# Graph attention on one core: rows of four slots instead of eight, taken as pairs of tiles, with node numbers and their offsets kept on chip

## The chip, the cores and the metric

The kernel runs on one core of a Trainium2 chip. The metric is the time of one execution on the device in microseconds (us), lower is better. Engines: PE is TensorE, DVE is VectorE, ACT is ScalarE, POOL is GpSimd, SP is SyncE (here it only issues DMAs).

## The reference

A graph has 6250 nodes with 256 numbers each and 200,000 edges (src, dst), in float32. For every edge a score is formed per head (8 heads of 32), a softmax runs over all edges of one src node, and the values of the dst nodes are summed with these weights. A dense part follows for every node. Cut to what matters:

```
qkv = (layernorm(x) @ W_qkv).reshape(nV, N, 3 * H); q, k, v = split(qkv)
scores = einsum('phi,phi->ph', q[src], k[dst]) / sqrt(H)
e = exp(scores - segment_max(scores, src)[src])
w = e / segment_sum(e, src)[src]
att = segment_sum(w[:, :, None] * v[dst], src).reshape(nV, N * H)
pre = layer_norm(att @ W_o + h); out = layer_norm(gelu(pre @ W_i) @ W_out2 + pre)
x = x + out;  x = x + shared_mlp(layernorm(x)) + gated top-2 of 4 experts
```

## The kernel before

Three stages follow each other.

**Order** (`build_order`, to about 507 us). DVE sorts the edges by src in a bitonic sort of 2^18 keys, 2048 per partition. Every node gets pads (keys with the node number but no dst) beside its edges. Rounds 12 to 18 of the sort work in two layouts, xs and ys; PE transposes between them (L328, L336) and ACT copies the result back (L364). In between PE and ACT form q, k and v of all nodes and SP writes them to tables in HBM: `q_rows`, and `kv_rows` with 2 KB per node. The sorted list is cut into rows of SL = 8 slots. Since every node has eight pads, all real edges of a row belong to one node, that of its last slot. 128 rows make a tile, and there are T = 245 tiles. For each row the node number and a flag (first row of its node or not) go to tables in HBM.

**Attention** (`build_attention`, about 507 to 3090 us). A step handles one tile (128 rows by 8 slots = 1024 slots); eight steps are unrolled, in a loop. All engines run the same steps with semaphores between them:

- SP loads the tile's indices, node numbers, first node number (broadcast) and flags from HBM (`tables`, L604 to L610), eight tiles ahead, and then the 128 rows of `q_rows` from the tile's first node on (`window`, L596).
- POOL gathers k and v: one indirect DMA per slot column, eight per tile (L638), 128 indices each, into one of four buffers `kv`. A pad's index is out of bounds, so nothing is moved for it. A buffer is free when the step four before has been weighed.
- PE expands q to rows with a transposed one-hot matrix (L789), after ACT has copied that matrix out of PSUM (L836, `copy_onehot`). DVE multiplies with k (L702) and reduces to scores (L712), then takes the row maximum (L723, L726).
- PE turns the maxima (L800) and the next one-hot matrix (L770); two scans on DVE over the 128 rows (L733, L736) give each row the maximum of its node so far; PE turns it back (L806), DVE subtracts it (L656, in the next step), ACT takes the exponential (L821).
- The products e * v are formed in `ev`: slots 0 to 6 on DVE (L665), slot 7 on ACT (L828, eight activations, one per head). PE sums them per node with the one-hot matrix (L759, two halves of eight matmuls, and L762 for the denominators). In step t it does the second half of tile t-3 and then the first half of tile t-2.
- ACT places the finished sums (`place`, L842 to L850) at a column offset that it loads into a register (L840).

There are two `ev` buffers, so the eighth slot on ACT (L828) waits until the sums of the tile two before it in that order, t-3 in step t, are finished:

```
for j in range(ON_DVE, SL): ...   # after: act.wait_ge(summed, t - 1)
```

What ACT does in a step, in this order, sets when the next expansion of q can begin:

```
copy_fade(*before(i, u)); exponentials(*before(i, u))
place(*before(*before(*before(i, u))))
copy_onehot(t + 1)
```

**Dense** (`build_dense`, 3090 to 4182 us): groups of 250 nodes; PE is busy most of the time. The change does not touch it.

Of the kernel before, what the change touches and what calls it, by code (L numbers as in the profile page):

```python
# [9 lines left out]
class Shape:  # L10


    def __init__(s, nodes, edges, dim, heads):
# [7 lines left out]
        s.SL = 8  # L21

        s.NB = 4
        s.MB = 8
        rows = -(-(edges + s.SL * nodes) // s.SL)
        s.RT = -(-rows // s.P)
        s.ROWS = s.RT * s.P
        s.SLOTS = s.ROWS * s.SL
# [14 lines left out]
def build_order(nc, S, K, x, src, dst, w_qkv):  # L43
# [12 lines left out]
    T0 = P  # L56
    T1 = T - T0
# [4 lines left out]
    assert SL == 8 and 0 < T1 <= P and 0 < S.E - S.WHOLE * P and S.EC + PADS <= L and (S.BLK - 1) % CH == 0  # L62
    with ExitStack() as ctx:  # L63
# [20 lines left out]
        slot = xs[1][:, 0:T * SL].bitcast(I32)  # L84
        node_i = sb("node_i", [P, T], I32)
        node_f = sb("node_f", [P, T], F32)
        node_r = sb("node_r", [P, 2, P], I32)
# [17 lines left out]
        node_ps = pb("node_ps", [P, 2, P], F32)  # L105
# [20 lines left out]
        def x_bit(j):  # L126
            return j if j < 2 else FREE - 1 if j == 2 else j - 1

        def y_bit(j):
            return j - FREE if j >= FREE else FREE - 2  # L130

        def y_end(k):
            return ys[(k - FREE + 1) % 2]
# [44 lines left out]
        def _(dve):  # L178
# [73 lines left out]
            for k in range(FREE + 1, TOP + 1):  # L252
                moves = 8 * (k - FREE - 1)
                for a in range(2):
                    dve.wait_ge(landed, moves + 2 * a + 2)
                    now = 0
                    for j in reversed(range(FREE - 1, k)):
                        compare(ys[now], ys[1 - now], y_bit(j), a * HALF, HALF)
                        now = 1 - now
                    dve.sem_inc(y_done, 1)  # L260
                for a in range(2):
                    dve.wait_ge(landed, moves + 2 * a + 6)
                    now = 0
                    for j in reversed(range(3, FREE - 1)):
                        compare(xs[now], xs[1 - now], x_bit(j), a * HALF, HALF)
                        now = 1 - now
                compare(xs[now], xs[1 - now], x_bit(2), 0, L)
                now = 1 - now
                for a in range(2):
                    compare(xs[now], xs[1 - now], x_bit(1), a * HALF, HALF)  # L270
                    compare(xs[1 - now], xs[now], x_bit(0), a * HALF, HALF)
# [4 lines left out]
                assert now == 0  # L276
# [7 lines left out]
            nc.vector.tensor_single_scalar(node_f[:], node_i[:], float(S.V - 1), ALU.min).then_inc(nodes, 1)  # L284
            dve.wait_ge(nodes_turned, 1)
            nc.vector.tensor_copy(node_r[0:T0, 0, :], node_ps[0:T0, 0, :])
            nc.vector.tensor_copy(node_r[0:T1, 1, :], node_ps[0:T1, 1, :]).then_inc(rows_ok, 1)
# [5 lines left out]
        def _(pe):  # L293
# [29 lines left out]
            def x_to_y(k, a):  # L323
                pe.wait_ge(x_done, 2 * (k - FREE - 1) + a + 1)
                v = xs[0][:].rearrange("p (h b c l) -> p h b c l", h=2, b=2, l=4)
                for b in range(2):
                    for l in range(4):
                        last = nc.tensor.transpose(turn_ps[a][b][:, l, :], v[:, a, b, :, l], K.ident[:])  # L328
                    last.then_inc(turned, 1)

            def y_to_x(k, a):
                pe.wait_ge(y_done, 2 * (k - FREE - 1) + a + 1)
                v = y_end(k)[:].rearrange("p (h b l c) -> p h b l c", h=2, b=2, l=4)
                for b in range(2):
                    for l in range(4):
                        last = nc.tensor.transpose(turn_ps[a][b][:, l, :], v[:, a, b, l, :], K.ident[:])  # L336
# [17 lines left out]
            nc.tensor.transpose(node_ps[0:T0, 0, :], node_f[:, 0:T0], K.ident[:])  # L354
            nc.tensor.transpose(node_ps[0:T1, 1, :], node_f[:, T0:T], K.ident[:]).then_inc(nodes_turned, 1)

        @block.scalar
        def _(act):
            at = [0]

            def land(out, a, b):
                at[0] += 1
                act.wait_ge(turned, at[0])
                nc.scalar.activation(out, turn_ps[a][b][:], ACT.Copy).then_inc(landed, 1)  # L364
# [37 lines left out]
            for k in range(FREE + 1, TOP + 1):  # L402
                y = ys[0][:].rearrange("p (h b l c) -> p h b l c", h=2, b=2, l=4)
                x_ = xs[0][:].rearrange("p (h b c l) -> p h b l c", h=2, b=2, l=4)
                for v in (y, x_):
                    for a in range(2):
                        for b in range(2):
                            land(v[:, a, b], a, b)
                for t in range(projected_after(k - 1), projected_after(k)):
                    project(t)  # L410
            rows = ys[0][:].rearrange("p (t b h l) -> p h b l t", b=2, h=2, l=4)
            for a in range(2):
                for b in range(2):
                    land(rows[:, a, b], a, b)
# [3 lines left out]
        def _(sp):  # L418
# [33 lines left out]
            sp.dma_start(table[0:T0, :], node_r[0:T0, 0, :]).then_inc(nodes_out, 16)  # L452
            sp.dma_start(table[T0:T, :], node_r[0:T1, 1, :]).then_inc(nodes_out, 16)
            sp.wait_ge(slots, 1)
            sp.dma_start(K.slot_table, slot).then_inc(slots_out, 16)
            sp.wait_ge(nodes_out, 48)
# [14 lines left out]
def build_attention(nc, S, K):  # L471

    P, D, H, SL, NB, MB, T = S.P, S.D, S.H, S.SL, S.NB, S.MB, S.RT
    GATHERS = 16 * SL
    ON_DVE = SL - 1
    EARLY = 2
    with ExitStack() as ctx:  # L480
# [9 lines left out]

        idx = sb("idx", [P, MB, SL], I32)
        node = sb("node", [P, MB], I32)
        first_node = sb("first_node", [P, MB], I32)
        flags = sb("flags", [H, MB, P + 1], F32)
        kv = [sb(f"kv{b}", [P, SL, 2 * D], F32) for b in range(NB)]
        q = [sb(f"q{m}", [P, D], F32) for m in range(MB)]
        hotT = sb("hotT", [P, P], F32)
        prod = sb("prod", [P, SL, D], F32)
        ev = [sb(f"ev{k}", [P, SL, D], F32) for k in range(2)]
        local = sb("local", [P, NB], F32)  # L500
        onehot = sb("onehot", [P, NB, P], F32)
        absent = sb("absent", [P, SL], F32)
        raw = sb("raw", [P, SL, H], F32)
# [978 lines left out]
```

## Time and profile before

| | before |
|---|---|
| median of 3 runs | 4183.89 us (4182.64 to 4185.94) |
| profiled execution, its own time | 4183.8 us |
| its span | 4182.0 us |
| mean granted TensorE clock, share of full speed | 0.81 |
| PE, DVE, ACT, POOL busy | 3057.2, 3108.0, 1441.0, 2029.9 us |

The busy time of an engine is that of its instructions; register, semaphore and DMA-issuing instructions do not count. A granted clock of 1.00 is 2.4 GHz and of 0.50 is 1.2 GHz. "Idle before <-X" is how long an engine stood still ahead of an instruction and what released it. Busy PE is not PE at its peak.

### The profile page before, as it was taken

To read this page: it belongs to the slowest core of one execution; us is meant where nothing else is said; L and a number is where in the kernel's file an instruction comes from. 1 tells how busy PE (TensorE), PEld (TensorE's weight loads), DVE (VectorE), ACT (ScalarE), POOL (GpSimd) and SP (SyncE) were. 2 spreads that over 40 slices of the span, in tenths; PEclk is the share of its full clock that TensorE was granted. 3 is DMA by queue.
4 is the path that set the end of the run, shared out by engine and by line. 5 is a ranking of instruction groups with operands and counts; after the bars stand their busy time and mean duration, and the time that the engine had idled before them with its cause. 6 is when DMAs were issued, how large, how long until landed. Compare 5 with 4: busy or idle time off the path is not lost. (4 is left out here: it accounts for less than half of the span.)

```text
span 4182.0 us, 62967 instructions
## 1 busy us (share of the span) xinstructions
PE 3057.2 (73%) x15264; PEld 2475.2 (59%) x15264; DVE 3108.0 (74%) x5803; ACT 1441.0 (34%) x5685; POOL 2029.9 (49%) x2065
## 2 busy tenths in 40 slices
PE   1454367777777777777777777777748999999998
PEld 1443356556665656666666666666636777777776
DVE  9999888888888888888888888888883544444444
ACT  2232233333333333333333433433322222222222
POOL 1000177777777777777777777777720000000000
PEclk9766678888888878888888878888878888888888
DMA  3211266666666666666666666666630000000000
GB/s 106 80 66 40 73 174 175 174 175 175 174 174 174 174 174 175 175 175 175 175 175 174 175 175 174 174 175 175 174 98 13 23 15 22 16 20 20 17 20 10
DMA packets 356503, 504.62 MB, mean 121 GB/s; under 512 B 149002, under 2 KB 224300, under 8 KB 356447
## 3 DMA queue, kind: packets, MB, share of 16 engines
q0 software_dynamic: 156800, 409.93, 34.8%
q1 hardware_dynamic: 199647, 94.03, 8.2%
q8 instruction: 24, 0.39, 0.0%
q14 instruction: 32, 0.26, 0.0%
HBM read 574.37 MB, written 33.39 MB: 145 GB/s over the span
## 5 line engine op out<-in xcount | busy, mean ns | idle before, releaser
L638 POOL DMA_INDIRECT att_kv<-kv_rows,att_idx x1960 | 1958.2, 999 | 598.5 <-issue 582.3
L759 PE MATMUL att_sums_ps<-att_onehot,att_ev 128*128 128x128 f32 x7840 | 1290.5, 332 | 0.0
L759 PEld LDWEIGHTS att_sums_ps<-att_onehot,att_ev 128*128 128x128 f32 x7840 | 1185.6, 239 | 76.1 <-issue 72.5
L702 DVE TENSOR_TENSOR att_prod<-att_kv,att_row_ps 128x2048 f32<-128x2048 f32 x245 | 560.6, 2288 | 392.8 <-DMA att_kv<-kv_rows,att_idx 392.6
L712 DVE TENSOR_REDUCE att_raw<-att_prod 128x64 f32<-128x2048 f32 x245 | 558.6, 2280 | 0.0
L1086 POOL TENSOR_TENSOR mlp_rstd<-mlp_var,mlp_minus_half 125x2 f32<-125x2 f32 x75 | 51.9, 692 | 1002.6 <-DVE mlp_var L1126 1002.6
L665 DVE TENSOR_TENSOR att_ev<-att_kv,att_e_ps 128x512 f32<-128x512 f32 x490 | 527.1, 1076 | 8.9 <-issue 6.3
L828 ACT ACTIVATE att_ev<-att_kv,att_e_act 128x32 f32<-128x32 f32 x1960 | 442.3, 308 | 62.4 <-PE att_sums_ps L762 52.3
L800 PE MATMUL att_maxT_ps<-ident,att_rowmax 128*8 128x128 f32 x245 | 68.9, 281 | 416.5 <-DVE att_rowmax L726 416.2
L821 ACT ACTIVATE att_e_ps<-att_shifted 128x64 f32<-128x64 f32 x245 | 55.8, 228 | 889.0 <-DVE att_shifted L656 889.0
L1155 DVE TENSOR_TENSOR mlp_z<-mlp_yb_ps,mlp_pre 125x512 f32<-125x512 f32 x25 | 17.3, 692 | 383.7 <-PE mlp_yb_ps L1302 383.7
L800 PEld LDWEIGHTS att_maxT_ps<-ident,att_rowmax 128*8 128x8 f32 x245 | 20.5, 84 | 456.0 <-issue 421.3
L1293 PE MATMUL mlp_mm_ps<-mlp_preT,mlp_w_i 128*128 128x250 f32 x800 | 234.1, 464 | 21.8 <-ACT mlp_preT L1386 21.8
L778 PEld LDWEIGHTS att_fade_ps<-att_fade,spreader 8*128 8x128 f32 x980 | 170.8, 244 | 108.4 <-issue 105.7
L1293 PEld LDWEIGHTS mlp_mm_ps<-mlp_preT,mlp_w_i 128*128 128x128 f32 x800 | 192.6, 244 | 63.4 <-issue 26.1
L789 PE MATMUL att_row_ps<-att_q,att_hotT 128*128 128x256 f32 x490 | 209.7, 517 | 16.8 <-issue 10.8
L806 PE MATMUL att_top_ps<-ident,att_top 8*128 8x8 f32 x245 | 50.7, 207 | 232.2 <-DVE att_top L736 232.2
L625 POOL MEMSET att_kv<- 128x4096 f32 x1 | 3.5, 3511 | 424.0 <-POOLq L63 424.0
L806 PEld LDWEIGHTS att_top_ps<-ident,att_top 8*128 8x128 f32 x245 | 35.4, 144 | 276.7 <-issue 276.7
L1302 PE MATMUL mlp_yb_ps<-mlp_w,mlp_inter 128*125 128x256 f32 x800 | 179.2, 382 | 17.3 <-ACT mlp_inter L1396 17.3
L778 PE MATMUL att_fade_ps<-att_fade,spreader 8*128 8x1 f32 x980 | 191.7, 296 | 0.2 <-ACT att_fade L871 0.2
L193 DVE TENSOR_TENSOR order_x<-order_x 128x512 f32<-128x512 f32 (+1 forms) x199 | 176.7, 888 | 9.2 <-ACT order_x L364 0.6
(190 smaller groups left out, 4547.2 us busy)
## 6 DMA issues: line engine op xcount, KB each, us to landing
att_kv<-kv_rows,att_idx POOLq DMA_INDIRECT x1960
att_q<-q_rows SPq DMA_DIRECT2D x245, 128.0 KB, 3.2
kv_rows<-order_qkv SPq DMA_DIRECT2D x48, 256.0 KB, 2.0
mlp_h<-h_rows SPq DMA_DIRECT2D x25, 250.0 KB
mlp_xr<-in_x_dram SPq DMA_DIRECT2D x25, 250.0 KB
out_dram<-mlp_res SPq DMA_DIRECT2D x25, 250.0 KB
order_h<-in_x_dram SPq DMA_DIRECT2D x6, 1024.0 KB
q_rows<-order_qkv SPq DMA_DIRECT2D x48, 128.0 KB, 1.7
```

The costliest lines, as they stand in the source:

```text
L193: nc.vector.tensor_tensor(b0, a0, a1, ALU.min)
L638: pool.indirect_dma_start(out=kv[b][:, j, :], out_offset=None, in_=K.kv_dram, in_offset=bass.IndirectOffsetOnAxis(ap=idx[:, u, j:j + 1], a ...
L665: nc.vector.tensor_tensor(ev[u % 2][:, slots].rearrange("p s (h c) -> p s h c", h=H), kv[b][:, slots, D:2 * D].rearrange("p s (h c) -> p s ...
L702: nc.vector.tensor_tensor(prod[:], kv[b][:, :, 0:D], q_ps.unsqueeze(1).to_broadcast([P, SL, D]), ALU.mult).then_inc(multiplied, 1)
L712: nc.vector.tensor_reduce(raw[:].rearrange("p s h -> p (s h)"), prod[:].rearrange("p s (h c) -> p (s h) c", h=H), AX.X, ALU.add)\
L759: nc.tensor.matmul(att_ps[u % 2][:, k, :], ev[u % 2][:, j, k * P:(k + 1) * P], onehot[:, b, :], start=j == 0, stop=j == SL - 1)
L778: last = nc.tensor.matmul(fade_ps[:, k:k + 1], K.spreader[:, k * P:(k + 1) * P], fade[:, b:b + 1], start=True, stop=True)
L789: nc.tensor.matmul(q_ps, hotT[:], q[u][:], start=True, stop=True).then_inc(expanded, 1)
L800: nc.tensor.transpose(maxT_ps[:], rowmax[:, b, :], K.ident[:]).then_inc(maxT, 1)
L828: last = nc.scalar.activation(ev[u % 2][:, j, h * S.HD:(h + 1) * S.HD], kv[b][:, j, D + h * S.HD:D + (h + 1) * S.HD], ACT.Copy, scale=e_ac ...
L1293: last = nc.tensor.matmul(mm_ps[m % 2][:, i, 0:N], w_i[:, k, c * P:(c + 1) * P], preT[:, k, :], start=k == 0, stop=k == 1)
L1302: last = nc.tensor.matmul(yb_ps[:, j, :], inter[:, c, j * TN:(j + 1) * TN], w_2[:, c, :], start=c == 0, stop=c == FC - 1)
```

## The change

A row has four slots and a node four pads, so there are 440 tiles. A step handles a pair of tiles (256 rows by 4 slots = 1024 slots) and there are 220 steps, four of them unrolled. What is per row doubles in a step: the one-hot matrices, the transposes, the expansion of q, the length of the scans, the windows of q, the denominators and the placing of sums. What is per slot stays. In the sums the halves are now the two tiles of a pair (`s`), each with both halves of the columns; PE does tile 1 of pair t-3 and then tile 0 of pair t-2 in step t. The node numbers of tiles and the offset of each row's node from its tile's first stay in SBUF (`K.node_i`, `K.local`), so the loads of `node` and `first_node` and the DVE subtraction (L679) go. The score buffer has a fifth slot that holds a very low number, which takes the place of L726. q and the transposed one-hot matrices no longer share a PSUM bank. The flags have a semaphore of their own, so POOL waits only for the indices. In the sort one comparison moves from the xs to the ys layout in every round from 12 on.

```diff
-        s.SL = 8
+        s.SL = 4
         rows = -(-(edges + s.SL * nodes) // s.SL)
-        s.RT = -(-rows // s.P)
+        s.RT = -(-rows // (2 * s.P)) * 2
+        s.PAIRS = s.RT // 2
...
-                    for j in reversed(range(FREE - 1, k)):
+                    for j in reversed(range(TURN, k)):
                         compare(ys[now], ys[1 - now], y_bit(j), a * HALF, HALF)
...
+            nc.vector.tensor_single_scalar(K.node_i[:], node_i[:], float(S.V - 1), ALU.min)
             dve.wait_ge(nodes_turned, 1)
...
+            then(nc.vector.tensor_tensor(K.local[:, 0:T], node_f[:], first_ps[:], ALU.subtract))
...
-                sp.dma_start(node[:, u:u + 1], K.node_table[bass.ds(t * P + 1, P)].rearrange("(p o) -> p o", o=1))\
-                  .then_inc(tabled[u], 16)
-                sp.dma_start(first_node[:, u:u + 1],
-                             K.node_table[bass.ds(t * P + 1, 1)].rearrange("(p o) -> p o", o=1).to_broadcast([P, 1]))\
-                  .then_inc(tabled[u], 16)
+                for s in range(2):
+                    n0 = sp.value_load(K.node_i[0:1, bass.ds(2 * t + s, 1)], min_val=0, max_val=S.V)
+                    sp.dma_start(q[m][:, s, :], K.q_dram[bass.ds(n0, P), :]).then_inc(windowed[m], 16)
...
-                for j in range(SL):
+                for j in range(W):
                     pool.indirect_dma_start(
-                        out=kv[b][:, j, :], out_offset=None, in_=K.kv_dram,
+                        out=kv[u][:, j, :], out_offset=None, in_=K.kv_dram,
...
-                nc.vector.tensor_scalar(onehot[:, b, :], K.iota_f[:], local[:, b:b + 1], None, ALU.is_equal)\
-                    .then_inc(hot, 1)
+                for s in range(2):
+                    last = nc.vector.tensor_scalar(onehot[:, u, s, :], K.iota_f[:], K.local[:, bass.ds(2 * t + s, 1)],
+                                                   None, ALU.is_equal)
+                last.then_inc(hot, 1)
...
-                nc.vector.tensor_reduce(rawmax[:], score[:, b].rearrange("p s h -> p h s"), AX.X, ALU.max)\
-                    .then_inc(rawmaxed, 1)
-                dve.wait_ge(rawmaxed, t + 1)
-                nc.vector.tensor_single_scalar(rowmax[:, b, :], rawmax[:], S.EMPTY, ALU.max).then_inc(maxed, 1)
+                nc.vector.tensor_reduce(rowmax[:, u], score[:, u].rearrange("p s j h -> p s h j"), AX.X, ALU.max)\
+                    .then_inc(maxed, 1)
...
+                nc.vector.tensor_tensor_scan(upto[:, m, :], flags[:, u, 0:PP], maxT_ps[:].rearrange("h s c -> h (s c)"),
+                                             upto[:, 1 - m, PP - 1:PP], ALU.add, ALU.max).then_inc(scanned, 1)
...
+            def attend(i, u, s):
+                if has(i, u, 1):
+                    pe.wait_ge(placed, 4 * (2 * t + s - 1))
+                for k in range(2):
+                    for j in range(SL):
+                        nc.tensor.matmul(att_ps[s][:, k, :], ev[u % 2][:, s * SL + j, k * P:(k + 1) * P],
+                                         onehot[:, u, s, :], start=j == 0, stop=j == SL - 1)
+                nc.tensor.matmul(den_ps[s], esum[:, u, s, :], onehot[:, u, s, :], start=True, stop=True)\
+                    .then_inc(summed, 1)
...
-                    act.wait_ge(summed, t - 1)
+                    act.wait_ge(summed, 2 * t - 2)
...
-                    place(*before(*before(*before(i, u))))
+                    place(*before(*before(*back)), 1)
+                if has(i, u, 2):
+                    place(*before(*back), 0)
                 copy_onehot(t + 1)
```

What the change does to the order on two engines. ACT before, in one step of the unrolled loop: L828 is the eighth slot, L840 to L850 are `place`, L836 is the copy of the one-hot matrix that the next expansion of q waits for.

```order
L828 ACTIVATE att_ev<-att_kv,att_e_act 128x32 [waits att_summed,att_exps_act]
L828 ACTIVATE att_ev<-att_kv,att_e_act 128x32 x7
L840 TENSOR_LOAD att_first_node
L840 ISA x2
L842 ACTIVATE att_new_att<-att_sums_ps 128x2 [waits att_summed]
...
L850 REGISTER_ALU
L850 ACTIVATE denT<-denT,att_new_den,att_fade 8x1
L836 ACTIVATE att_hotT<-att_row_ps 128x128 [waits att_expanded,att_turned,att_placed]
```

ACT in the changed kernel, the same place of a step; L860 to L872 are `place`, L855 is the copy of both one-hot matrices.

```order
L872 ACTIVATE denT<-denT,att_new_den 8x1
L860 TENSOR_LOAD node_i [waits att_placed]
L860 ISA x2
L862 ACTIVATE att_new_att<-att_sums_ps 128x2 [waits att_summed]
L863 ACTIVATE att_new_den<-att_sums_ps 8x1
L864 ISA
L864 ACTIVATE attT<-att_sums_ps 128x2x127
...
L872 REGISTER_ALU
L872 ACTIVATE denT<-denT,att_new_den,att_fade 8x1
L855 ACTIVATE att_hotT<-att_hot_ps 128x256 [waits att_expanded,att_turned,att_placed]
```

A whole second `place` with its register load stands between the first and the copy; the load waits until the first is done.

PE before, from the turning of the maxima to the denominators: L800 turns them, L770 the one-hot matrix, L806 the maxima back, L789 expands q, L778 spreads the fade factors, L759 and L762 are the sums of tile t-3.

```order
L800 MATMUL att_maxT_ps<-ident,att_rowmax 8x128 [waits att_scanned]
L767 REGISTER_ALU
L770 MATMUL att_row_ps<-ident,att_onehot 128x128 [waits att_multiplied,att_hot]
L802 REGISTER_ALU
L806 MATMUL att_top_ps<-ident,att_top 128x8 [waits att_scanned,att_shifts]
L789 MATMUL att_row_ps<-att_q,att_hotT 128x256 [waits att_turneds,att_windowed1]
L778 MATMUL att_fade_ps<-att_fade,spreader 128x1 [waits att_fadesT,att_fades]
L778 MATMUL att_fade_ps<-att_fade,spreader 128x1
L759 MATMUL att_sums_ps<-att_onehot,att_ev 128x128 x8
L762 MATMUL att_sums_ps<-att_onehot,att_esum 8x128
```

PE in the changed kernel, the same place, where L816, L781, L824, L804, L790, L768 and L770 do the same in that order.

```order
L816 MATMUL att_maxT_ps<-ident,att_rowmax 8x128
L775 REGISTER_ALU
L781 MATMUL att_hot_ps<-ident,att_onehot 128x128 [waits att_fadesT,att_turneds,att_hot]
L781 MATMUL att_hot_ps<-ident,att_onehot 128x128
...
L804 MATMUL att_q_ps<-att_q,att_hotT 128x256 [waits att_multiplied,att_turneds,att_windowed1]
L804 MATMUL att_q_ps<-att_q,att_hotT 128x256
L790 MATMUL att_hot_ps<-att_fade,spreader 128x1 [waits att_fadesT,att_fades]
L790 MATMUL att_hot_ps<-att_fade,spreader 128x1
...
L768 MATMUL att_sums_ps<-att_onehot,att_ev 128x128 [waits att_placed]
L768 MATMUL att_sums_ps<-att_onehot,att_ev 128x128 x7
L770 MATMUL att_sums_ps<-att_onehot,att_esum 8x128
```

The order is the same; each of the short operations stands there twice, and the sums of pair t-3 begin behind two expansions instead of one.

## Rows read from the trace of the kernel before

**Rows 1.** The page: span, and granted TensorE clock in tenths by slice.

```profile
span 4182.0 us, 62967 instructions
PEclk9766678888888878888888878888878888888888
```

**Rows 2.** Busy time of each engine by stretch, then granted clock, DMA share, GB/s.

```profile
core 0: us, PE busy (x) PEld busy (x) DVE busy (x) ACT busy (x) POOL busy (x), PEclk, DMA share, GB/s
1100.00:1600.00 500.00, 372.75 (x2059) 303.82 (x2057) 412.78 (x720) 199.51 (x960) 383.17 (x384) 0.81 0.63 174
```

**Rows 3.** Line 638, the gathers: durations, idle time before, who waited.

```profile
L638 POOL DMA_INDIRECT att_kv<-kv_rows,att_idx x1960: 994/998/1270, 511.6 to 3066.2; - x196
  issue: 582.3, 1907
  DVE att_prod L702: 392.6, 241
```

**Rows 4.** Instructions in order of time, one whole step from 3059.10.

```profile
3059.10 2.29 DVE L702 TENSOR_TENSOR att_prod<-att_kv,att_row_ps 128x2048 f32<-128x2048 f32 x1 [1.73 <-DMA att_kv<-kv_rows,att_idx]
3061.94 1.80 ACT L828 ACTIVATE att_ev<-att_kv,att_e_act 128x32 f32<-128x32 f32 x8
3063.65 0.15 ACT L842 ACTIVATE att_new_att<-att_sums_ps 128x2 f32<-128x2 f32 x1
3064.72 0.37 ACT L850 ACTIVATE denT<-denT,att_new_den,att_fade  x1
3065.24 0.28 ACT L836 ACTIVATE att_hotT<-att_row_ps 128x128 f32<-128x128 f32 x1
3065.70 0.41 DVE L736 TENSOR_TENSOR_SCAN att_top<-att_flags,att_upto 8x128 f32<-8x128 f32 x1
3068.77 2.29 DVE L702 TENSOR_TENSOR att_prod<-att_kv,att_row_ps 128x2048 f32<-128x2048 f32 x1 [0.98 <-DMA att_kv<-kv_rows,att_idx]
```

**Rows 5.** Instructions in order of time, two steps from 1502.54.

```profile
1502.54 1.22 PE L789 MATMUL att_row_ps<-att_q,att_hotT 128*128 128x256 f32 x2
1508.35 0.60 PE L762 MATMUL att_sums_ps<-att_onehot,att_esum 128*8 128x128 f32 x2
1508.87 2.97 PE L759 MATMUL att_sums_ps<-att_onehot,att_ev 128*128 128x128 f32 x16
1509.04 1.81 ACT L828 ACTIVATE att_ev<-att_kv,att_e_act 128x32 f32<-128x32 f32 x8 [0.42 <-PE att_sums_ps L762]
1513.29 0.68 PE L789 MATMUL att_row_ps<-att_q,att_hotT 128*128 128x256 f32 x2
1514.42 2.05 PE L759 MATMUL att_sums_ps<-att_onehot,att_ev 128*128 128x128 f32 x16
1516.40 0.39 PE L762 MATMUL att_sums_ps<-att_onehot,att_esum 128*8 128x128 f32 x2
1516.72 2.05 PE L759 MATMUL att_sums_ps<-att_onehot,att_ev 128*128 128x128 f32 x16
```

**Rows 6.** The same columns as rows 2, stretches of 2 us.

```profile
1504.00:1506.00 2.00, 2.00 (x10) 1.99 (x10) 0.27 (x1) 0.17 (x1) 1.39 (x3) 0.50 0.76 231
1514.00:1516.00 2.00, 2.00 (x18) 1.99 (x19) 0.99 (x2) 0.17 (x1) 1.44 (x2) 1.00 0.60 134
1520.00:1522.00 2.00, 0.63 (x2) 0.27 (x2) 1.92 (x8) 1.72 (x9) 1.69 (x2) 0.77 0.60 149
```

**Rows 7.** Line 840, the load of a node number into a register of ScalarE.

```profile
L840 ACTq TENSOR_LOAD <-att_first_node x245: 272/278/484, 559.2 to 3086.4; - x123
L840 ACTq FUSED_REGOPS  x245: 152/152/177, 559.7 to 3086.7; - x123
```

**Rows 8.** Instructions in order of time, the first step.

```profile
525.18 2.29 DVE L702 TENSOR_TENSOR att_prod<-att_kv,att_row_ps 128x2048 f32<-128x2048 f32 x1 [4.47 <-DMA att_kv<-kv_rows,att_idx]
```

**Rows 9.** Instructions in order of time, between two rounds of the sort.

```profile
442.51 0.60 ACT L364 ACTIVATE order_y<-order_turn_ps 128x512 f32<-128x512 f32 x1 [0.26 <-PE order_turn_ps L328]
444.08 0.69 DVE L193 TENSOR_TENSOR order_y<-order_y 128x512 f32<-128x512 f32 x1
```

More of the change, by code:

```diff
@@ L55, in build_order @@
     PADS = S.BLK * SL
-    T0 = P
-    T1 = T - T0
+    SLB, TURN = S.SLB, S.SLB + 7
+    BLOCKS, LOWS = 2 ** (FREE - TURN), 2 ** (SLB - 1)
+    CHUNKS = [(c * P, min(P, T - c * P)) for c in range(-(-T // P))]
     SB = 4
@@ L587, in has @@
         def has(i, u, back):
-            return not isinstance(i, int) or MB * i + u >= back
+            return not isinstance(i, int) or NB * i + u >= back
         @block.sync
@@ L617, in step @@
                     window(*before(*before(i, u)))
-            tiles(sp, step)
-            tables(*after(*LAST), T - 1)
+            pairs(sp, step)
             window(*before(*LAST))
@@ L709, in step @@
                     .then_inc(absents, 1)
-                offsets(*after(i, u))
                 dve.wait_ge(multiplied, t + 1)
@@ L784, in step @@
             def step(i, u):
-                t, b = MB * i + u, u % NB
-                pe.wait_ge(windowed[u], 16 * (i + 1))
+                t = NB * i + u
+                back = before(i, u)
+                pe.wait_ge(windowed[u % 2], 32 * (2 * i + u // 2 + 1))
                 pe.wait_ge(turneds, t + 1)
-                nc.tensor.matmul(q_ps, hotT[:], q[u][:], start=True, stop=True).then_inc(expanded, 1)
                 if not starts(i, u):
-                    spread_fade(*before(i, u))
+                    pe.wait_ge(multiplied, t)
+                for s in range(2):
+                    last = nc.tensor.matmul(q_ps[:, s, :], hotT[:, s, :], q[u % 2][:, s, :], start=True, stop=True)
+                last.then_inc(expanded, 1)
+                if not starts(i, u):
+                    spread_fade(*back)
                 if has(i, u, 3):
-                    attend(*before(*before(*before(i, u))), 1)
+                    attend(*before(*before(*back)), 1)
                 if has(i, u, 2):
-                    attend(*before(*before(i, u)), 0)
+                    attend(*before(*back), 0)
                 pe.wait_ge(maxed, t + 1)
@@ L805, in step @@
                 pe.sem_inc(turns_pe, 1)
-                nc.tensor.transpose(top_ps[:], top[:, b, :], K.ident[0:H, 0:H]).then_inc(topped, 1)
-            tiles(pe, step)
+                for s in range(2):
+                    last = nc.tensor.transpose(top_ps[:, s, :], top[:, u % 2, s * P:(s + 1) * P], K.ident[0:H, 0:H])
+                last.then_inc(topped, 1)
+            pairs(pe, step)
             spread_fade(*LAST)
@@ L810, in _ @@
             for t in (before(*LAST), LAST):
-                for k in range(2):
-                    attend(*t, k)
+                for s in range(2):
+                    attend(*t, s)
         @block.scalar
```

383 lines of the change are left out of this document (199 added, 184 removed).

## The prediction, written before the changed kernel ran

> **What bounds the kernel now.** I read the page first for where the time lies. Its span is 4182.0 us, and the granted clock is mostly 7 or 8 tenths from the second slice on [rows 1]; the sort ends at about 507 us, attention at about 3090 us, and the dense part is not touched. So the busy time by stretch comes next: in 500 us of attention DVE is busy 413, PE 373, POOL 383 and ACT 200, and the granted TensorE clock is 0.81 [rows 2]. No engine is full by this measure. The line of the gathers says which one sets the pace: each gather takes 998 ns, the 1960 of them start from 511.6 to 3066.2 us, which is 1.304 us from one to the next, and nearly all of POOL's idle time is "issue", 0.30 us a gather, waiting for nobody [rows 3]. POOL is never held up; eight gathers are 10.43 us, and that is the step. DVE waits 392.6 us in total for their landing, 1.6 us a step [rows 3]. In the timeline of one step the product (L702) starts at 3059.10 and the next at 3068.77, after 0.98 us of waiting, so DVE's own chain of a step is 8.7 us [rows 4]. The other engines have slack behind the gathers, and the question is how much of it the change uses up.
>
> **What is saved.** 220 steps of eight gathers are 1760 instead of 1960. The price of a gather does not depend on how many indices are pads (the shortest is 994 ns, the median 998) [rows 3], so a step of POOL stays 10.43 us. 200 gathers by 1.304 us are 260.8 us. The real edges move the same 2 KB each, a ninth more per gather; DMA is busy 0.63 of the stretch at 174 GB/s [rows 2], and with a ninth more gathered bytes and a second q window of 128 KB in 10.43 us it stays under 0.8 by these rates, so I take the transfers as covered. If they were not, the gathers' landings would be late by the excess, the sign of which is the same as that of my forecast.
>
> **What DVE gets.** Two scans of 256 elements instead of 128, one more one-hot compare, less the subtraction and L726. The scan took 0.41 us for 128 elements, while the product took 2.29 us for 2048, that is 0.14 us per 128 [rows 4]. Bounds for 128 more elements in a scan are thus 0.14 and 0.41 us; I take 0.27, since the fixed part does not repeat. The Trainium skill ("DVE: opcode table, instruction layouts, handler registers and perf-mode slots", section 6, Datapath and trigger behaviour) says that the built-in scan runs at half throughput. By it the added 128 elements are 0.29 us where full throughput would give 0.14, and the chain would be 0.3 us shorter per step by the latter; the row agrees with the former. DVE's chain becomes 8.7 + 0.55 + 0.2 - 0.35, about 9.1 us. It stays under 10.43, so these edits cost nothing as long as gathers cover them; without that cover they are 0.4 us a step.
>
> **What ACT gets.** This is the term that decides. Before, ACT starts the eighth slot (L828) at 3061.94, starts `place` at 3063.65, ends it at 3065.09 (L850) and copies the one-hot matrix (L836) at 3065.24 [rows 4]. From L828 to L836 that is 3.30 us, and 1.44 of it is one `place`. After, a second `place` stands in between, and its register load waits for the first to finish. A load is 0.28 us and the arithmetic behind it 0.15 [rows 7]; with 0.15 us from the first one's end to the load (as from L850's end to L836 [rows 4]) and 0.1 behind it, the gap is 0.7. The nearest rows bound it: 0.15 if all of it hid, 1.1 if each part came twice. L828 to the copy is then 3.30 + 1.44 + 0.7 = 5.44 us. The copy is twice as wide: between 0.28 and 0.56 us, taken 0.4, and 0.1 for the hand-over to PE (0.09 from L762's end to L828 [rows 5]). So the next expansion of q starts 5.94 us after L828 starts.
>
> **When L828 starts.** It needs two things: the shift behind the product (2.84 us after its start [rows 4]), and the sums of tile t-3, whose `ev` buffer it reuses. At 2.4 GHz the expansion starts at 1513.29 and these sums are done at 1516.79, 3.50 us; at 1.2 GHz it is 1502.54 to 1508.95, 6.41 us, and there ACT did start right then, at 1509.04, after a wait of 0.42 [rows 5]. The granted clock in those stretches was 1.00 and 0.50 [rows 6]. After the change the expansion of q has twice the work ahead of the sums. 16 matmuls of 128 columns took 1.98 us from first start to L762 at the high clock [rows 5]; the two more expansions are worth four such, 0.5 us, and at the low clock twice that at least and 0.93 by the ratio of the stretches (6.41 to 3.50), taken 0.93. So L828 starts 4.1 us after the expansion at the high clock and 7.4 at the low one. With 5.94 us for the rest, **a step is 10.1 us at 2.4 GHz and 13.4 us at 1.2 GHz**. Before, this same loop through ACT was shorter than 10.43 at either clock (3.6 + 3.3 + 0.4 = 7.3 and 10.2), which is why POOL could set the pace.
>
> **Which clock.** Within a pair of steps of before: the sums run to 1511.84, PE is quiet with short operations until the sums start again at 1514.42, and the clock stays up through that step. The next sums end at 1518.77, now early, and PE has little to do until 1524, with 0.63 us of work in the stretch from 1520 to 1522: there the clock falls (0.77) [rows 5, 6]. So a quiet stretch of 2.6 us kept the clock and one of over 5 us lost it, and steps alternate. After the change both kinds of step leave a long one. At the high clock two sets of sums end about 6.3 us after the expansion, and the next begin at 10.1 + 1.6: 5.4 us. At the low clock the sums end near 10 and the next begin near 15: 5 us, since the second `place` and the load hold back q. That is the side where the clock fell. In the quiet stretch there are more short matmuls than before (four expansions for two, twice the transposes), which speaks the other way. I take three steps in four as low: 0.75 x 13.4 + 0.25 x 10.1 = 12.6 us.
>
> The Trainium skill ("TensorE: Matmul & The Clock Gate", section HAM oscillation) tells of a kernel whose PE waits in every round, so that the clock falls and each round starts at the low one. By that rule all steps would be low, 13.4 us, and the time about 4584 us; rows 5 and 6 show it in every other step only.
>
> **The sum.** First to last product before: 525.18 to 3068.77 [rows 4, 8], 2543.6 us for 244 steps. After: 219 steps of 12.6 are 2759.4, or +215.8. In the sort the same number of comparisons remains, but after the first half of a round is handed over only one comparison of half width and a scaling cover the transposes and copies, 1.33 us less than before. ACT's copy was done at 443.11 and DVE began at 444.08 [rows 9], 0.97 of cover; 0.4 us are missing in each of 7 rounds, about 3 us. Tables of 440 instead of 245 columns and two more DMAs before the flags: 3 us. The drain at the end places more tiles: 3 us. Between 0 and 20 us for these together, taken 9. 4183.8 (the profiled execution's own time, 0.1 under the median) + 215.8 + 9 = **4409 us**.
>
> **Rivals.** (1) The gathers stay the bound: the clock stays high because PE has more work, every step is under 10.43, and 219 x 10.43 = 2284 gives 3933 us. For it: POOL is the only bound in the profile, and the high-clock loop of 10.1 fits under it, by 0.3 us; a shorter gap between the placements helps. Against: the low clock in under one step in ten breaks it. (2) Low steps alternate with high ones as before: (13.4 + 10.1) / 2 = 11.75, 2573 us, giving 4222. (3) The low clock is spread as its mean share, 0.81, says (0.38 of the time): 10.1 + 0.38 x 3.3 = 11.35, 2486, giving 4135 us. Faster and slower part at a step of 11.57 us ((2543.6 - 9) / 219), that is at low clock in 45% of the steps. (4) All steps low, 4584.
>
> **Numbers.** Forecast, most steps low (4250 to 4560): 0.50. Alternating (4192 to 4250): 0.13. All low or worse, over 4560: 0.03. Spread or partly low (3950 to 4175): 0.17. Gathers the bound (3925 to 3950): 0.14. The rest, 0.03, lies within 0.2% of before, which is about what a measurement of this kernel can tell from no change. Faster 0.31, same 0.03, slower 0.66. The range takes in the gathers' case: 3925 to 4560. The forecast's own range is 4250 to 4560.
>
> **What would show it.** In the changed kernel: idle time ahead of the gathers released by DVE or ACT instead of "issue"; products more than 12 us apart; ACT's copy of the one-hot matrices ahead of the expansion, with PE waiting for it; L847 waiting for the sums; a granted clock in attention of 0.75 or less. If gathers still follow every 1.30 us, the ACT loop is wrong. If the step is long with the clock at 1.00, the gap between placements is mis-sized. If the sort is longer by over 20 us, the moved comparison costs more than I saw.

## The result, and the profile after

The changed kernel takes 4257.99 us (median of 4 runs, 4252.78 to 4259.88) against 4184.33 us for the kernel before in the same session (4182.64 to 4185.94). The ratio is 1.0174, with a 95% interval of 1.0156 to 1.0192. It is slower, as forecast, but by 74 us (1.7%) and not by 225. The profiled execution took 4252.78 us.

Lines of its page, the first and last of which answer to rows 1:

```profile
span 4251.0 us, 67767 instructions
PE 3212.6 (76%) x15734; PEld 2585.1 (61%) x15734; DVE 3029.8 (71%) x5214; ACT 1595.9 (38%) x6726; POOL 1852.1 (44%) x1865
PEclk9776677777777777877777777777777888888888
```

The same stretch as in rows 2 (core, stretch, busy time and instructions of PE, PEld, DVE, ACT, POOL, then granted clock, DMA share, GB/s):

```profile
1100.00:1600.00 500.00, 392.42 (x2102) 318.30 (x2102) 387.30 (x586) 225.64 (x1134) 338.71 (x336) 0.79 0.63 179
```

DVE and POOL are less busy than before (387 for 413, 339 for 383), PE and ACT more, and none is full. The busy times don't show what sets the pace. The line of the gathers does, which answers to rows 3:

```profile
L645 POOL DMA_INDIRECT att_kv<-kv_rows,att_idx x1760: 992/998/1447, 517.8 to 3118.0; - x196
  issue: 533.6, 1630
  DVE att_ev L674: 287.3, 129
  DVE att_prod L705: 8.2, 2
```

A gather still takes 998 ns. But POOL now stands still 287 us for a free buffer (before it was 16.2 us, in waits of at most 0.3), and DVE waits 8.2 us for landings where it waited 392.6 [rows 3]. Gathers are early, so something else is late. The waits of the attention stage (engine and line, what it waited for, total us, times, longest) name it:

```profile
ACT att_ev L847 <- PE att_sums_ps L770: 387.5, 186, 3.4
POOL att_kv L645 <- DVE att_ev L674: 287.3, 129, 3.2
DVE att_prod L705 <- PE att_q_ps L804: 246.1, 209, 2.1
```

Of each kernel's step two lengths are read from the starts in its trace, over all steps: from the expansion of q (L804) to the eighth slot (L847), and from there to the copy of the one-hot matrices (L855). The copy and its hand-over to PE (0.4 to 0.5 us) close the loop. Here is the timeline of one step, with the instructions of that loop and one scan. A float32 matmul stands in the trace as two records, so x16 at L768 are eight matmuls and x4 at L804 two:

```profile
1500.88 1.71 PE L804 MATMUL att_q_ps<-att_q,att_hotT 128*128 128x256 f32 x4 [1.26 <-ACT att_hotT L855]
...
1502.63 2.29 DVE L705 TENSOR_TENSOR att_prod<-att_kv,att_q_ps 128x2048 f32<-128x2048 f32 x1 [1.77 <-PE att_q_ps L804]
...
1503.46 3.79 PE L768 MATMUL att_sums_ps<-att_onehot,att_ev 128*128 128x128 f32 x16
...
1507.17 0.60 PE L770 MATMUL att_sums_ps<-att_onehot,att_esum 128*8 128x128 f32 x2
...
1507.87 1.80 ACT L847 ACTIVATE att_ev<-att_kv,att_e_act 128x32 f32<-128x32 f32 x8 [2.35 <-PE att_sums_ps L770]
...
1509.58 0.15 ACT L862 ACTIVATE att_new_att<-att_sums_ps 128x2 f32<-128x2 f32 x1
...
1510.58 0.73 DVE L736 TENSOR_TENSOR_SCAN att_upto<-att_flags,att_upto,att_maxT_ps 8x256 f32<-8x256 f32 x1 [1.09 <-PE att_maxT_ps L816]
...
1511.46 0.17 ACT L862 ACTIVATE att_new_att<-att_sums_ps 128x2 f32<-128x2 f32 x1 [0.72 <-ACT denT L872]
...
1513.13 0.38 ACT L855 ACTIVATE att_hotT<-att_hot_ps 128x256 f32<-128x256 f32 x1 [0.16 <-ACT denT L872]
...
1513.62 1.10 PE L804 MATMUL att_q_ps<-att_q,att_hotT 128*128 128x256 f32 x4 [1.19 <-issue]
...
1514.76 2.29 DVE L705 TENSOR_TENSOR att_prod<-att_kv,att_q_ps 128x2048 f32<-128x2048 f32 x1 [1.09 <-PE att_q_ps L804]
```

Every link is there: L847 waits 2.35 us for the sums of pair t-3 (the first L770), one placing (L862) follows, 0.72 us of register load lie between it and the second, then come the copy and the expansion, and the product waits for that. From L804 to L804 it is 12.74 us in this step, and 11.31 in the next one (to 1524.93). Around it the granted clock (columns as above):

```profile
1502.00:1504.00 2.00, 2.00 (x8) 1.47 (x7) 1.37 (x1) 0.17 (x1) 1.70 (x2) 0.50 0.61 186
1508.00:1510.00 2.00, 2.00 (x18) 1.82 (x17) 1.49 (x6) 2.00 (x12) 1.39 (x3) 0.98 0.55 189
1512.00:1514.00 2.00, 0.64 (x4) 0.58 (x5) 1.63 (x3) 1.44 (x6) 0.00 (x0) 1.00 0.55 166
1514.00:1516.00 2.00, 2.00 (x11) 1.63 (x10) 1.24 (x1) 0.17 (x1) 1.08 (x2) 0.72 0.22 64
1516.00:1518.00 2.00, 2.00 (x11) 2.00 (x11) 2.00 (x4) 0.36 (x2) 1.70 (x2) 0.50 0.75 196
1518.00:1520.00 2.00, 2.00 (x16) 1.66 (x16) 2.00 (x5) 0.77 (x4) 1.39 (x3) 0.92 0.72 207
```

The clock is 1.00 (2.4 GHz) while PE is nearly idle, falls to 0.50 (1.2 GHz) just as the long work begins, and is back while the sums still run, those of pair t-3 or of pair t-2. From 600 to 3100 us the clock is already low at the start of 13% of the expansions; in 73% it is high there and falls within 2.2 us, half of the time within 0.9; in 13% it stays high up to L847.

Where the 69 us of span came from: the first product starts at 531.02 instead of 525.18 (+5.8); 219 steps of 11.88 us (531.02 to 3132.00, 2601.0 us) stand for 244 of 10.42 (2543.6), which is +57.4; what follows the last product takes 1119.0 instead of 1113.2 (+5.8).

### The profile page after: what moved, and what is told of

Its sections match the earlier page's. It is cut to its first block and busy times, and to the rows that moved or that the text cites. A ratio compares the mean times of both kernels' runs of the same rounds, so it can differ in the third digit from the quotient of the medians.

```text
span 4251.0 us, 67767 instructions
## 1 busy us (share of the span) xinstructions
PE 3212.6 (76%) x15734; PEld 2585.1 (61%) x15734; DVE 3029.8 (71%) x5214; ACT 1595.9 (38%) x6726; POOL 1852.1 (44%) x1865
## 5 line engine op out<-in xcount | busy, mean ns | idle before, releaser
L645 POOL DMA_INDIRECT att_kv<-kv_rows,att_idx x1760 | 1780.4, 1012 | 821.8 <-issue 533.6
L768 PE MATMUL att_sums_ps<-att_onehot,att_ev 128*128 128x128 f32 x7040 | 1256.8, 351 | 0.7 <-ACT denT L872 0.7
L768 PEld LDWEIGHTS att_sums_ps<-att_onehot,att_ev 128*128 128x128 f32 x7040 | 1158.3, 257 | 76.5 <-issue 72.1
L705 DVE TENSOR_TENSOR att_prod<-att_kv,att_q_ps 128x2048 f32<-128x2048 f32 x220 | 503.3, 2288 | 259.6 <-PE att_q_ps L804 250.0
L847 ACT ACTIVATE att_ev<-att_kv,att_e_act 128x32 f32<-128x32 f32 x1760 | 397.2, 308 | 393.0 <-PE att_sums_ps L770 392.0
L716 DVE TENSOR_REDUCE att_raw<-att_prod 128x64 f32<-128x2048 f32 x220 | 501.3, 2278 | 0.0
L674 DVE TENSOR_TENSOR att_ev<-att_kv,att_e_ps 128x512 f32<-128x512 f32 (+1 forms) x440 | 472.8, 1075 | 20.0 <-issue 16.7
L804 PE MATMUL att_q_ps<-att_q,att_hotT 128*128 128x256 f32 x880 | 314.8, 492 | 224.2 <-ACT att_hotT L855 113.6
L804 PEld LDWEIGHTS att_q_ps<-att_q,att_hotT 128*128 128x128 f32 x880 | 178.2, 224 | 258.5 <-issue 176.5
L736 DVE TENSOR_TENSOR_SCAN att_upto<-att_flags,att_upto,att_maxT_ps 8x256 f32<-8x256 f32 x220 | 161.5, 734 | 220.1 <-PE att_maxT_ps L816 219.8
L824 PE MATMUL att_top_ps<-ident,att_top 8*128 8x8 f32 x440 | 56.8, 199 | 314.2 <-DVE att_top L739 314.2
L824 PEld LDWEIGHTS att_top_ps<-ident,att_top 8*128 8x128 f32 x440 | 43.2, 136 | 360.4 <-issue 360.4
L790 PEld LDWEIGHTS att_hot_ps<-att_fade,spreader 8*128 8x128 f32 x880 | 171.1, 270 | 107.8 <-issue 106.4
L770 PE MATMUL att_sums_ps<-att_onehot,att_esum 128*8 128x128 f32 x880 | 194.6, 309 | 0.0
L790 PE MATMUL att_hot_ps<-att_fade,spreader 8*128 8x1 f32 x880 | 189.8, 316 | 1.4 <-ACT att_fade L896 1.4
```

The lines of the kernel that those rows point to most:

```text
L645: pool.indirect_dma_start(out=kv[u][:, j, :], out_offset=None, in_=K.kv_dram, in_offset=bass.IndirectOffsetOnAxis(ap=idx[:, u, j:j + 1], a ...
L674: nc.vector.tensor_tensor(ev[u % 2][:, slots].rearrange("p s (h c) -> p s h c", h=H), kv[u][:, slots, D:2 * D].rearrange("p s (h c) -> p s ...
L705: nc.vector.tensor_tensor(prod[:].rearrange("p (s j) c -> p s j c", s=2), kv[u][:, :, 0:D].rearrange("p (s j) c -> p s j c", s=2), q_ps[:] ...
L716: nc.vector.tensor_reduce(raw[:].rearrange("p s h -> p (s h)"), prod[:].rearrange("p s (h c) -> p (s h) c", h=H), AX.X, ALU.add)\
L768: nc.tensor.matmul(att_ps[s][:, k, :], ev[u % 2][:, s * SL + j, k * P:(k + 1) * P], onehot[:, u, s, :], start=j == 0, stop=j == SL - 1)
L770: nc.tensor.matmul(den_ps[s], esum[:, u, s, :], onehot[:, u, s, :], start=True, stop=True)\
```

## The experiments

**The theory:** the loop expansion, sums of pair t-3, L847 by way of the `ev` buffer, two placings, copy, expansion sets the step, and TensorE's clock sets how long its first part is. **Rivals:** the gathers or DMA still set it, with a new wait; or something else that the change added does (scans, windows of q, offsets), and the waits on ACT are only where it shows. If the loop is the cause, three cures must each give the gathers back their pace: move a placing out of the loop, cut the `ev` wait, or keep the clock up.

**One placing moved behind the copy** (4 runs). In the order of ACT's step:

```diff
-                if has(i, u, 2):
-                    place(*before(*back), 0)
                 copy_onehot(t + 1)
...
                 nc.scalar.activation(fade[:, u:u + 1], drop[:, u:u + 1], ACT.Exp).then_inc(fades, 1)
+                if has(i, u, 2):
+                    place(*before(*back), 0)
```

> The changed kernel, but ScalarE copies the one-hot matrices (and takes the fade exponential) before the second placing of a step instead of behind it. Theory (the loop of q expansion, sums of pair t-3, eighth slot, two placings and copy sets the step): 2.1 us leave ScalarE's part; what is next is TensorE's and VectorE's chain (sums of both tiles, maxima turned, two scans, expansion), 11.6 us where the clock was low for the sums and about 9.5 where it was not, so steps of 10.9 us and about 4045 us; 3941 if the gathers' 10.43 us is reached. Rival (VectorE, TensorE or the gathers set the step and ScalarE only follows): within 15 us of 4258.

Measured: 3945.06 us (3941.63 to 3946.62), 0.9430 of the kernel before (0.9415 to 0.9446). The step is 10.47 us, L847 to the copy 3.23 instead of 5.28. Its gathers:

```profile
  issue: 525.8, 1724
  DVE att_ev L674: 10.7, 35
  DVE att_prod L705: 112.6, 116
```

POOL hardly stands still for a buffer any more, and DVE waits for landings again. Nothing was taken away: the same two placings run, in another place of the same queue, and 313 us are gone. What else the change added is all still in this kernel, so it is not by itself what slowed it. The 4045 us that I named first are missed by 100. I had put the chain of TensorE and VectorE at 11.6 us in a slow step and taken the mean at 10.9. From expansion to expansion the steps of over 11 us do take 11.6 in the mean, but they are 29% of all, and the others take 10.0; the mean is the gathers' pace.

**Four `ev` buffers** (2 runs). The wait on ACT is shown; the same wait of the first product of DVE (L674) is relaxed with it, at which the changed kernel stood for 3.2 us in all:

```diff
-        ev = [sb(f"ev{k}", [P, W, D], F32) for k in range(2)]
+        ev = [sb(f"ev{k}", [P, W, D], F32) for k in range(4)]
...
-                if has(i, u, 2):
-                    act.wait_ge(summed, 2 * t - 2)
+                if has(i, u, 4):
+                    act.wait_ge(summed, 2 * t - 6)
```

> The changed kernel with four ev buffers instead of two, so the eighth slot on ScalarE no longer waits for the sums of pair t-3. Theory: it starts 2.8 us behind the product, 4.2 to 4.7 us behind the expansion instead of 6.2 on average, and the ScalarE part is 10.2 us; TensorE's and VectorE's chain of up to 11.6 us is next, so steps of about 10.9 us and 4045 us. Rival (the wait is not on the path): within 15 us of 4258.

Measured: 3953.32 us (3945.92 to 3960.73), ratio 0.9449 (0.9427 to 0.9471); step 10.56 us. With both placings ahead of the copy, expansion to L847 fell from 6.16 to 4.40 us. This is the other end of the loop, and the cure is as good. It goes less far: the placings now wait for the sums, and DVE waits only 6.5 us for landings, so the loop and the gathers are about level.

```profile
ACT att_new_att L862 <- PE att_sums_ps L770: 175.1, 198, 2.0
```

POOL hardly waits for a buffer (8.5 us). The 0.13 us over 10.43 are in the gathers, which take 1012 ns in the mean here, against 999 in the kernel before; the reason is open.

**Unread matmuls that keep PE busy** (4 runs). Nine matmuls of 128 columns per step are added, into a bank that the next expansion overwrites:

```diff
                 turn_onehot(*after(i, u))
+                for _ in range(5):
+                    nc.tensor.matmul(q_ps[:, 0, 0:P], K.ident[:], K.ident[:], start=True, stop=True)
...
                 last.then_inc(topped, 1)
+                for _ in range(4):
+                    nc.tensor.matmul(q_ps[:, 0, 0:P], K.ident[:], K.ident[:], start=True, stop=True)
```

> The changed kernel with nine more matmuls per step that nobody reads (128 columns, ident by ident, into the bank of q between its reading and its writing), five behind the turning of the one-hot matrices and four behind that of the maxima, where TensorE is quiet. Theory (the low clock in the sums makes the step long): the granted clock rises to over 0.95, the expansion to the eighth slot takes 4.1 us in nearly all steps, the loop is 10.0 us, gathers set the pace again: 3941 us, at most 4000. Rival (the clock only follows from a loop that is long for another reason, and more TensorE work makes it longer): 4258 or more.

Measured: 3932.68 us (3930.46 to 3934.85), ratio 0.9401 (0.9385 to 0.9417). This is the fastest complete version. The stretch of 1100 to 1600 us, and the gathers:

```profile
1100.00:1600.00 500.00, 439.63 (x3264) 368.85 (x3264) 439.12 (x668) 256.79 (x1291) 383.20 (x384) 1.00 0.71 205
```

```profile
  issue: 520.6, 1707
  DVE att_ev L674: 15.9, 52
  DVE att_prod L705: 225.9, 200
```

PE is busier than in any other version with eight gathers, the clock is 1.00, and the step is 10.43 us with expansion to L847 at 4.43 and L847 to the copy unchanged (5.27). So the clock's part of the loop is shown by itself. DMA carries 205 GB/s here, more than the 179 of the changed kernel, so transfers did not limit that one.

**Seven gathers instead of eight** (2 runs). The last of the eight slot columns of a pair, which is the fourth slot of the rows of tile 1, then holds zeros for k and v, so the values of its edges are missing from the output:

```diff
-    GATHERS = 16 * W
+    GATHERS = 16 * (W - 1)
...
-                for j in range(W):
+                for j in range(W - 1):
                     pool.indirect_dma_start(
```

> The changed kernel with seven gathers per step instead of eight; the eighth slot's k and v are left as zeros, so its edges' values are left out. Theory: the gathers are no longer what a step waits for, within 10 us of 4258. Rival (gathers or their landing still set the step): an eighth less of the gathers' 2295 us, about 3970 us.

Measured: 4256.92 us (4256.78 to 4257.05), step 11.89. What POOL waits for is now mostly a buffer:

```profile
  DVE att_ev L674: 613.4, 188
```

An eighth of all gathers is gone, POOL stands still so much longer, and the time is that of the changed kernel. The gathers, and with them the transfers, are not what it waits for.

**The same with the unread matmuls** (2 runs, same zeros). This takes both the clock and the gathers away, to see the loop alone.

> The changed kernel with the nine unread matmuls and with seven gathers per step instead of eight; the eighth slot's k and v stay zeros, so its edges' values are left out. Theory (with the clock high the gathers set the pace at 10.43 us, and the loop of about 10.1 us is close behind): the step falls to about 10.1 us, 3933 - 219 x 0.33 = 3860 us. Rival (the loop is 10.43 us by itself and the gathers only happen to match): within 10 us of 3933.

Measured: 3835.17 us (3834.92 to 3835.43); step 9.97 us, three quarters of all steps between 9.89 and 10.03. Expansion to L847 is 3.99, L847 to the copy 5.28. The prediction had 10.1 us for the loop at 2.4 GHz. POOL waits 160.5 us for a buffer here, against 15.9 with eight gathers, so it is the loop that sets this step. Three of its instructions:

```profile
1507.67 1.03 PE L804 MATMUL att_q_ps<-att_q,att_hotT 128*128 128x256 f32 x4
1508.74 2.29 DVE L705 TENSOR_TENSOR att_prod<-att_kv,att_q_ps 128x2048 f32<-128x2048 f32 x1 [0.75 <-PE att_q_ps L804]
1511.14 0.39 PE L770 MATMUL att_sums_ps<-att_onehot,att_esum 128*8 128x128 f32 x2
```

**The register load of the second placing issued ahead of the first** (2 runs; `first_of` does the load):

```diff
+                n2 = first_of(*before(*back), 0) if has(i, u, 2) else None
                 if has(i, u, 3):
...
-                    place(*before(*back), 0)
+                    place(*before(*back), 0, n2)
```

> The changed kernel, but the register load of the second placing is issued before the first placing instead of behind it. Theory: the gap of 0.72 us between the two placings falls to 0.15 to 0.3 us, 0.45 to 0.55 us less per step where ScalarE is last, about 4258 - 219 x 0.5 = 4150 us. Rival (the load is hidden or the placings are off the path): within 15 us of 4258.

Measured: 4057.46 us (4056.22 to 4058.70), ratio 0.9684 (0.9665 to 0.9703), step 10.98. The gap between placings went as meant:

```profile
1510.87 0.28 ACT L876 ACTIVATE denT<-denT,att_new_den  x1
1511.26 0.17 ACT L866 ACTIVATE att_new_att<-att_sums_ps 128x2 f32<-128x2 f32 x1
```

L847 to the copy fell by 0.61 us (5.28 to 4.67). But the step fell by 0.90, more than expected, since expansion to L847 fell too, from 6.16 to 5.77: the low clock covers 0.59 of that stretch here and 0.71 in the changed kernel. A shorter loop leaves PE less quiet, and its clock pays something back. That fits the direction of the miss; what decides in which step the clock falls was not tried by itself.

**Delay put into ACT before** (8, 2 and 2 runs). In the kernel before, 10 activations on 32 numbers each, with a wait for the last of them, were added between `place` and the copy, then 17 and 25:

```diff
                     place(*before(*before(*before(i, u))))
+                    for n in range(10):
+                        last = nc.scalar.activation(idle_act[:, n, :], K.iota_f[:, 0:32], ACT.Copy)
+                    last.then_inc(idled, 1)
+                    act.wait_ge(idled, t - 2)
```

> The kernel before with ten small activations (32 elements each, into a tile that nobody reads) between placing and the copy of the one-hot matrix, about 2.1 us more on ScalarE, which is as much as the second placing with its load costs in the changed kernel. Theory: the loop through ScalarE is then 6.4 + 3.3 + 2.1 + 0.4 = 12.2 us where the clock is low for the sums and under 10.43 otherwise; steps of about 11.3 us and 4184 + 244 x 0.9 = 4400 us. Rival (ScalarE is busy 40% only and has the room): within 15 us of 4184.

Measured: 4191.27 us (4189.10 to 4193.18) against 4189.19 before in that session, ratio 1.0004 (0.9994 to 1.0015). No change, where 4400 was expected. The trace says why:

```profile
1502.24 1.30 ACT L872 ACTIVATE att_idle_act<-iota_f 128x32 f32<-128x32 f32 x10
```

Ten of them take 1.30 us; I had priced them at 2.1 by those of L828, which start 0.21 apart. With 1.3 the loop is 5.39 + 4.66 + 0.43 = 10.48 us, which is just the pace of the gathers. So the kernel before had over a microsecond of slack in this loop on average, and the test was too weak. The two stronger ones:

> As the run with ten small activations in the kernel before, but with 17. Ten took 1.30 us and not the 2.1 I had put them at, and the loop through ScalarE came to 5.39 + 4.66 + 0.43 = 10.48 us, just the pace of the gathers. Theory: 17 take 2.15 us, the loop is at least 5.4 + 5.5 + 0.4 = 11.3 us, 4184 + 244 x 0.9 = 4400 us, with POOL waiting for VectorE. Rival (ScalarE has the room, the extra work stays hidden): within 15 us of 4184.

> The same with 25 small activations. Theory: 3.1 us, 1.0 more than with 17, so about 244 us more than that run, 4640. Rival: within 15 us of 4184.

Measured: 4457.66 us (4449.30 to 4466.03), ratio 1.0644 (1.0593 to 1.0695), step 11.50; and 4813.69 us (4811.19 to 4816.19), ratio 1.1494 (1.1461 to 1.1527), step 12.99. The waits with 17, then those with 25:

```profile
PE att_row_ps L791 <- ACT att_hotT L838: 466.1, 216, 2.5
ACT att_ev L830 <- PE att_sums_ps L764: 383.4, 206, 2.3
DVE att_prod L704 <- PE att_row_ps L791: 383.3, 216, 2.6
```

```profile
PE att_row_ps L791 <- ACT att_hotT L838: 623.2, 191, 3.5
DVE att_prod L704 <- PE att_row_ps L791: 593.7, 191, 3.5
```

The delay alone, with rows of eight slots, brings the waits and the kind of loss of the changed kernel. The loop is 5.61 + 5.50 + 0.4 and 6.17 + 6.45 + 0.4 us. Both times are longer than expected, 4458 for 4400 and 4814 for 4640, by the first part: with 25 the low clock covers 0.92 of it.

**Two cures together** (4 runs each): four buffers with the placing moved, and the matmuls with the placing moved.

> Four ev buffers and the one-hot copy before the second placing, together. Theory: ScalarE's part is then about 8 us and never last; TensorE's and VectorE's chain remains, 11.6 us at the low clock and 9.5 at the high one, so no more is gained than by either alone: 4045 us, 3941 if the gathers set the pace. Rival (the two gains add): 3941 where each alone gave 4045.

> The nine matmuls that nobody reads and the one-hot copy before the second placing, together. Theory: both parts of the loop are under 10.43 us, VectorE's chain is 9.1 us, so the gathers set the pace in every step: 3935 to 3945 us, products 10.43 us apart and granted clock over 0.95. Rival (the transfers of a ninth more rows and two windows of q are next): gathers that stay 1.30 us apart but land later, or a step over 10.6 us and over 3980 us.

Measured: 3950.55 us (3943.55 to 3952.34) and 3941.18 us (3938.12 to 3943.10), ratios 0.9430 (0.9415 to 0.9446) and 0.9408 (0.9392 to 0.9424). Steps 10.48 and 10.45. The gains don't add: each cure alone already comes to the gathers' pace (10.43 to 10.56). The 4045 named first for the former is missed as above.

| kernel | us | step | expansion to L847 | L847 to copy | low clock in the former |
|---|---|---|---|---|---|
| changed | 4257.99 | 11.88 | 6.16 | 5.28 | 0.71 |
| load first | 4057.46 | 10.98 | 5.77 | 4.67 | 0.59 |
| placing behind the copy | 3945.06 | 10.47 | 5.68 | 3.23 | 0.56 |
| four `ev` buffers | 3953.32 | 10.56 | 4.40 | 5.56 | 0.54 |
| unread matmuls | 3932.68 | 10.43 | 4.43 | 5.27 | 0.00 |
| unread matmuls, 7 gathers | 3835.17 | 9.97 | 3.99 | 5.28 | 0.00 |
| before | 4184.33 | 10.42 | 6.02 | 3.40 | 0.52 |

All but the first column of numbers are means over the steps, from the starts in each trace; the last one is the share of the stretch from expansion to L847 that ran at 1.2 GHz; in the kernel before L828 and L836 stand for L847 and the copy. The sum of both parts and 0.4 to 0.5 is the step where the loop is the bound, and less where the gathers are.

## Why the prediction came out as it did

- **What bounds the kernel before, and the 200 gathers.** Right. The median of a gather stayed 998 ns (the mean went from 999 to 1012), and with the loop out of the way the step is 10.43 to 10.56 us; the best version is 250 us faster than the kernel before in its session (4183.17), of the 260.8 forecast as saved. That POOL was "never held up" before was a little too strong, at 16.2 us in all. The rival with the gathers as the bound (3933 us) is what the cures measure, 3933 to 3953.
- **DVE's edits and the transfers cost nothing.** Right: DVE waits for landings again with the placing moved (112.6 us) and with the matmuls (225.9), and at the gathers' pace DMA is busy 0.71 of the time, under the 0.8 forecast. The scan of 256 took 0.73 and 0.68 us against 0.41 for 128 [rows 4], +0.27 as taken. The Trainium skill ("DVE: opcode table, instruction layouts, handler registers and perf-mode slots", section 6, Datapath and trigger behaviour) has the built-in scan at half throughput. The trace agrees: 128 more elements cost 0.27 us, about twice the 0.14 of the product.
- **ACT from L847 to the copy.** 5.44 us were forecast, 5.28 measured. The gap was 0.72 (0.7 forecast), the copy 0.38 (0.4). The first placing was cheaper than the 1.44 us taken for each: it has no fade factor and ends with 0.46 and 0.28 us where the second takes 0.65 and 0.37 (in the step above 1.17 and 1.51 us in all).
- **The loop at each clock.** Expansion to L847 was forecast at 4.1 us high and 7.4 low. Measured: 4.06 at the least and 7.22 at the most over all steps, and 3.99 with the clock always up. At 2.4 GHz the loop is 9.97 us, forecast 10.1.
- **Which clock: the term that was mis-sized.** The step that failed is "I take three steps in four as low: 0.75 x 13.4 + 0.25 x 10.1 = 12.6 us". It measured 11.88, and 0.72 us times 219 steps is 158 us; the forecast was high by 151. The two ends were about right: from expansion to expansion the shortest step is 9.76 us and the longest 13.02. But I took each step as wholly low or wholly high, and most lie between. In 13% of the steps none of expansion to L847 runs at the low clock (4.07 us in the mean); in the other 87% more than half of it does, but they average 6.48 us and not 7.4, and only a fifth of all are over 7. In most of them the clock falls only after the expansion has begun, and in 55% of all steps it is high again when L847 starts (0.72, 0.50, 0.92 in the windows above). So 0.87 x 6.48 + 0.13 x 4.07 = 6.17 us stand in place of 0.75 x 7.4 + 0.25 x 4.1 = 6.6: the low steps were more than I took, and cheaper. That is 0.4 of the 0.72 us; 0.16 is ACT's part (above), the rest the copy with its hand-over (0.44 for 0.5) and rounding up. Two of the signs named for the forecast were missed for the same reason: a granted clock of 0.75 or less (0.79 measured), and products more than 12 us apart (11.88 in the mean, over 12 in 69% of the steps).
- **The alternating and the spread clock.** Alternating gave a step of 11.75 and 4222 us, nearer in size than my forecast. But its picture is not what happened: one short step (10.8 us) follows on several long ones (about 12.1), three quarters of all being 11.89 or longer. The spread one took 0.38 as the low share; the whole stage measured 0.43 (0.37 before), but in the stretch where it counts it is 0.71. A mean over the stage was the wrong share to use, since the clock was low above all while the loop ran through PE.
- **All steps low.** The Trainium skill ("TensorE: Matmul & The Clock Gate", section HAM oscillation) tells of a kernel whose PE waits for a DMA in every round and starts each round at the low clock. The trace differs here: 13% of the expansions start at the low clock, and in 73% it falls only afterwards. The time for all steps low, 4584 us, was 326 too high for the same reason as mine: only part of each round ran at 1.2 GHz.
- **Around the loop.** Forecast 9 us, measured 5.8 before the first product and 5.8 behind the last. The products' 57.4 us against 215.8 are the whole miss.

## What to carry to other kernels

An engine that is busy 226 of 500 us can set the pace, if a chain through its queue closes on itself: add up such loops (buffer wait, work, hand-over) beside the busy times, with the slack of each, and price an added operation against the slack. In a queue that runs in order, what releases another engine goes ahead of what nobody waits for soon; here that alone was worth 313 us. Where a loop passes through TensorE, price it at the clock that this stretch of the step gets and for as long as it gets it, and count the clock's answer to a change of length as part of the change.

## What the runs showed that I had not expected

- Work that nobody reads made the kernel 325 us faster than the changed one: nine matmuls per step, a granted clock of 1.00 instead of 0.79 in attention. It is a cure of about equal worth to mending the loop, and adds nothing to it (3941 with both).
- The clock was 1.00 while PE was busy 0.64 of 2 us and 0.50 a few microseconds later while it was busy all the time. In this kernel the work behind the quiet time pays for it: with the nine matmuls in the quiet time the clock stayed at 1.00.
- 0.61 us less on ACT gave 0.90 us less per step, and 8 activations more in the kernel before (17 to 25, 0.95 us) gave 1.49. In both the low share of expansion to L847 moved with it (0.71 to 0.59, and up to 0.92), so the clock widens both.
